# A relational table made inside the edge pass before it, with turned products and four tiles a bank

**Profiler page.** The page is one execution under the profiler, slowest core; times in us unless marked ns, Lnnn a source line. Parts: engine busy times, 40 slices in busy tenths (PEclk is TensorE's granted clock), DMA queues, the critical chain, the costliest instruction groups (busy, mean ns, idle before and its releaser), DMA issues. The chain is left out here.

```text
span 3228.9 us, 41391 instructions
## 1 busy us (share of the span) xinstructions
PE 2080.2 (64%) x11006; PEld 1783.1 (55%) x11006; DVE 1552.4 (48%) x4079; ACT 730.3 (23%) x1663; POOL 1449.4 (45%) x1504
## 2 busy tenths in 40 slices
PE   3365555562299249677777779577777532988970
PEld 2233333332289238666666668566666532888870
DVE  4566666657266665322222145222222442877873
ACT  1111111122155124100000034000000012777760
POOL 0677777720300400477777700677777423000006
PEclk9555555555599669755555589555555555999995
DMA  3333333321332115433333345333333334554544
GB/s 106 101 102 102 101 101 101 101 79 52 127 130 98 54 68 195 143 105 105 105 105 105 101 147 194 107 104 105 104 105 105 114 108 152 191 186 167 192 152 120
DMA packets 246332, 382.79 MB, mean 119 GB/s; under 512 B 48346, under 2 KB 188174, under 8 KB 245893
## 3 DMA queue, kind: packets, MB, share of 16 engines
q0 software_dynamic: 70704, 196.84, 20.9%
q1 hardware_dynamic: 175460, 184.21, 17.0%
HBM read 285.37 MB, written 96.18 MB: 118 GB/s over the span
## 5 line engine op out<-in xcount | busy, mean ns | idle before, releaser
L1027 PE MATMUL ep_ps<-ep_hot,ep_ring 128*128 128x32 f32 x3328 | 752.2, 402 | 316.9 <-DMA ep_ring<-rel_table,relI 215.7
L1008 POOL DMA_INDIRECT ep_ring<-rel_table,relI x832 | 788.1, 947 | 289.1 <-issue 289.1
L1027 PEld LDWEIGHTS ep_ps<-ep_hot,ep_ring 128*128 128x128 f32 x3328 | 725.3, 330 | 344.4 <-DVE ACC L1050 287.3
L1050 DVE TENSOR_TENSOR ACC<-ACC,ep_ps 128x64 f32 x832 | 184.7, 222 | 820.9 <-PE ep_ps L1027 739.0
L707 POOL DMA_INDIRECT ga_ring<-h_table,srcI x416 | 448.3, 1078 | 219.9 <-issue 219.9
L1449 PE MATMUL ex_py<-ex_w_lo,ex_h_hi 128*128 128x256 f32 x720 | 213.4, 296 | 18.0 <-DVE ex_h_lo L1568 17.2
L1449 PE MATMUL ex_ph<-ex_x_lo,ex_w_hi 128*128 128x256 f32 (+1 forms) x592 | 188.2, 318 | 29.4 <-ACT ex_h_hi L1514 18.9
L1450 PE MATMUL ex_py<-ex_w_hi,ex_h_lo 128*128 128x256 f32 x720 | 204.4, 284 | 0.0
L1451 PE MATMUL ex_py<-ex_w_hi,ex_h_hi 128*128 128x256 f32 x720 | 204.3, 284 | 0.0
L1739 DVE TENSOR_TENSOR rg_rows<-rg_p,rg_b 128x512 f32<-128x512 f32 x200 | 138.3, 691 | 116.9 <-PE rg_p L1708 116.9
L1513 ACT ACTIVATE ex_hT<-ex_ph,ex_b1c 128x256 f32<-128x256 f32 (+1 forms) x296 | 154.4, 521 | 173.6 <-PE ex_ph L1451 169.4
(11 more groups left out here) (328 smaller groups left out, 3501.8 us busy)
## 6 DMA issues: line engine op xcount, KB each, us to landing
rel_table<-rg_rows SPq DMA_DIRECT2D x50, 1024.0 KB
Y<-in_L_ffn_W SPq DMA_DIRECT2D x30, 1024.0 KB
Z<-in_L_ffn_W SPq DMA_DIRECT2D x30, 1024.0 KB
ep_ring<-rel_table,relI POOLq DMA_INDIRECT x832, 2.7
slots_in<-zrow SPq DMA_DIRECT2D x6, 2048.0 KB, 13.3
Y<-in_L_ffn_w SPq DMA_DIRECT2D x8, 1024.0 KB
Z<-in_L_ffn_w SPq DMA_DIRECT2D x8, 1024.0 KB
ga_ring<-h_table,srcI POOLq DMA_INDIRECT x416
```

The lines of the kernel that those rows point to most:

```text
L1008: pool.indirect_dma_start(ring[:, k, :], None, table, bass.IndirectOffsetOnAxis(index[:, tile:tile + 1], axis=0)).then_inc(s_g[k // 4], 16)
L1027: ins = nc.tensor.matmul(b[:, j * WIN:(j + 1) * WIN], ring[:, s * CK + k, j * P:(j + 1) * P], hot[:, s, k, :], start=True, stop=True)
L1050: dve.tensor_tensor(acc, acc, b.rearrange("p (j w) -> p j w", j=KD), ALU.add).then_inc(s_acc, 1)
```

**Timings so far.**

- median of 3 runs: 3234.99 us (3234.38 to 3235.67)
- the profiled execution's own time: 3230.61 us
- its span: 3228.9 us
- PE busy: 2080.2 us, 64%
- DVE busy: 1552.4 us, 48%
- ACT busy: 730.3 us, 23%
- POOL busy: 1449.4 us, 45%
- gathers of both edge passes: x832, 946 ns median, starts from 1330.5 to 2545.5 us

**Task.**

```python
def _rgcn_layer(x, W, b, src, dst, edge_type, num_nodes):
    xt = jnp.einsum('ni,rio->rno', x, W)          # 8 relations
    msg = jax.nn.relu(xt[edge_type, src] + b)
    return jax.ops.segment_sum(msg, dst, num_segments=num_nodes)
src, dst = (edge_index[0], edge_index[1])
h = _rgcn_layer(x, W0, b0, src, dst, edge_type, x.shape[0])
h = _rgcn_layer(h, W1, b1, src, dst, edge_type, x.shape[0])
```

**Modification.** The second table stage goes away as a stage of its own. In the first edge pass, from chunk 3 of 26 on, the engines also make node tile c - 3 of the second table: VectorE splits the tile out of `ACC` (both parts; the high part was a cast on GpSimd before), TensorE's six products for two relations stand between the products of four edge tiles and their transposes, VectorE adds the bias after its additions to `ACC`, ScalarE applies the relu, and SyncE stores the tile. Tiles 23 and 24 follow after the last chunk. The weights are loaded, rounded on ScalarE (chunk 1) and split on VectorE (chunk 2) inside the pass. The two layers now have a table each in HBM.

In both passes the products are turned: the 128 x 32 one-hots are stationary and the gathered rows (256 wide) move; four edge tiles fill the four partition groups of one PSUM bank. ScalarE copies a bank to SBUF, TensorE transposes it (two transposes for four tiles), and VectorE adds as before. `ACC` is zeroed by ScalarE instead of VectorE. The flag also counts lanes whose first target node lags the edge order too far for the schedule; two fewer SBUF tensors live through all stages (`Y` is allocated by stretches).

```diff
--- before.py
+++ after.py
@@ -46,6 +46,7 @@
 WIN = 32
+LAG = 3
 XQ = 5
...
+            step(dve.scalar_tensor_tensor(late[:], g.iotap[0:LANES, 0:1], -float(P // 2), tile_i[:, 0, 0:1], ALU.mult, ALU.add))
+            step(dve.tensor_scalar(late[:], late[:], -float(P // 2) * (2 * LAG - 2), None, ALU.is_lt))
+            step(dve.scalar_tensor_tensor(late[:], g.iotap[0:LANES, 0:1], 2.0 * SURE, late[:], ALU.is_lt, ALU.mult))
+            step(dve.tensor_tensor(ws[:], ws[:], late[:], ALU.add))
...
-def edge_pass(nc, g, table, index, layer):
+def table_chunks(eng, g, begin, body, last, again):
+    unsorted = eng.value_load(g.unsorted[0:1, 0:1], min_val=0, max_val=E)
+    begin(0, 0)
+    for c in range(2 * SLOTS):
+        body(c, c % SLOTS, c // SLOTS, True, c - LAG if c >= LAG else None, c > LAG)
+    with eng.Fori(0, (SURE - 1) // SLOTS - 2) as i:
+        for s in range(SLOTS):
+            body(i * SLOTS + (2 * SLOTS + s), s, i + 2, True, i * SLOTS + (2 * SLOTS + s - LAG), True)
+    for c in range((SURE - 1) // SLOTS * SLOTS, SURE):
+        body(c, c % SLOTS, c // SLOTS, c < SURE - 1, c - LAG, True)
+    last()
+    with eng.If(unsorted > 0):
+        begin(SURE, SURE % SLOTS)
+        for c in range(SURE, CHUNKS):
+            body(c, c % SLOTS, c // SLOTS, c < CHUNKS - 1, None, False)
+        again()
+def edge_pass(nc, g, layer):
     G4 = CK // 4
-    NBK = 6
-    PRE = 4 * NBK
+    R2 = NREL // 2
+    table, tables = g.Gtabs[layer], layer == 0
+    assert LAG == SLOTS and NT % SLOTS == 1
+    IN_PASS = SURE - LAG
+    stored = [len(range(s, NT, SLOTS)) for s in range(SLOTS)]
     with ExitStack() as ctx:
         sb = lambda n, s, d=F32: ctx.enter_context(nc.sbuf_tensor(f"ep{layer}_{n}", s, d))
         ring = sb("ring", [P, RING, D])
         hot = sb("hot", [P, SLOTS, CK, WIN])
-        ps = [ctx.enter_context(nc.psum_tensor(f"ep{layer}_ps{k}", [P, 512], F32)) for k in range(NBK)]
+        part = sb("part", [P, 2, D])
+        ps_A = [ctx.enter_context(nc.psum_tensor(f"ep{layer}_A{k}", [P, 512], F32)) for k in range(2)]
+        ps_B = [ctx.enter_context(nc.psum_tensor(f"ep{layer}_B{k}", [P, 512], F32)) for k in range(2)]
         s_turn = g.sem("ep_turn"); s_zero = g.sem("ep_zero")
         s_g = [g.sem(f"ep_gathered{k}") for k in range(RING // 4)]
-        s_hot = g.sem("ep_hot"); s_mm = g.sem("ep_products"); s_acc = g.sem("ep_added")
+        s_hot = g.sem("ep_hot"); s_mm = g.sem("ep_products"); s_cp = g.sem("ep_parts"); s_tp = g.sem("ep_turned"); s_acc = g.sem("ep_added")
+        if tables:
+            NW = KD * NREL
+            raw = g.Z[:, 0:NW, :]
+            w_hi = sb("w_hi", [P, KD, NREL, D], F32R); w_lo = sb("w_lo", [P, KD, NREL, D], F32R)
+            flat = lambda w, q: w[:].rearrange("p k r d -> p (k r) d")[:, q:q + 2, :]
+            b2 = sb("b2", [P, 2, D])
+            x_hi = sb("x_hi", [P, SLOTS, KD, P], F32R); x_lo = sb("x_lo", [P, SLOTS, KD, P], F32R)
+            rows = g.Z[:, 0:SLOTS * NREL, :].rearrange("p (s r b) d -> p s r (b d)", s=SLOTS, b=2)
+            ps = [ctx.enter_context(nc.psum_tensor(f"ep{layer}_r{k}", [P, 512], F32)) for k in range(R2)]
+            s_w = g.sem("ep_weights"); s_whi = g.sem("ep_w_hi"); s_wlo = g.sem("ep_w_lo")
+            s_xh = g.sem("ep_x_hi"); s_xl = g.sem("ep_x_lo"); s_rel = g.sem("ep_rel"); s_bias = g.sem("ep_bias"); s_relu = g.sem("ep_relu")
+            s_st = [g.sem(f"ep_stored{s}") for s in range(SLOTS)]
         block = ctx.enter_context(nc.Block())
+        def chunks(eng, begin, body, last, again):
+            if tables:
+                table_chunks(eng, g, begin, body, last, again)
+            else:
+                each_chunk(eng, g, begin, lambda c, s, i, more: body(c, s, i, more, None, False))
...
         @block.gpsimd
         def _(pool):
@@ -1003,56 +1068,198 @@
                     k = tile % RING
                     if tile % 4 == 0:
                         if tile >= RING:
-                            pool.wait_ge(s_mm, tile + 4 - RING)
+                            pool.wait_ge(s_mm, (tile - RING) // 4 + 1)
                         pool.sem_inc(s_turn, 1)
                     pool.indirect_dma_start(ring[:, k, :], None, table,
-                                            bass.IndirectOffsetOnAxis(index[:, tile:tile + 1], axis=0)).then_inc(s_g[k // 4], 16)
+                                            bass.IndirectOffsetOnAxis(g.relI[:, tile:tile + 1], axis=0)).then_inc(s_g[k // 4], 16)
             fetch(range(SURE * CK))
             with pool.If(unsorted > 0):
                 fetch(range(SURE * CK, T))
+        @block.sync
+        def _(sp):
+            if tables:
+                unsorted = sp.value_load(g.unsorted[0:1, 0:1], min_val=0, max_val=E)
+                for k in range(KD):
+                    sp.dma_start(raw[:, k * NREL:(k + 1) * NREL, :], g.rW1[:, k * P:(k + 1) * P, :].rearrange("r p o -> p r o")).then_inc(s_w, 16)
+                sp.dma_start(b2[:], bcast(g.rb1, 0, 2).partition_broadcast(P)).then_inc(s_w, 16)
+                for s in range(SLOTS):
+                    sp.dma_start(g.scrap[s:s + 1, :], g.zrow[0:1, :]).then_inc(s_st[s], 16)
+                out = g.Gtabs[1][0:ZERO_ROW, :].rearrange("(r n) d -> n r d", n=NP)
+                def store(t, s, u, n):
+                    sp.wait_ge(s_relu, u * R2 + R2)
+                    sp.dma_start(out[bass.ds(t * P, P), :, :], rows[:, s].rearrange("p a (b d) -> p (a b) d", b=2)).then_inc(s_st[s], 16)
+                with sp.Fori(0, NT // SLOTS) as i:
+                    for s in range(SLOTS):
+                        store(i * SLOTS + s, s, i * SLOTS + s, None)
+                store(NT - 1, 0, NT - 1, None)
+                with sp.If(unsorted > 0):
+                    anew(sp, store)
+                    for s in range(SLOTS):
+                        sp.wait_ge(s_st[s], 16 * (2 * stored[s] + 1))
+                for s in range(SLOTS):
+                    sp.wait_ge(s_st[s], 16 * (stored[s] + 1))
+        @block.scalar
+        def _(act):
+            for j in range(KD):
+                nc.scalar.activation(g.ACC[:, j, :].rearrange("p (a c) -> p a c", c=AW // 16), bcast(g.zrow[:, 0:AW // 16], 1, 16), ACT.Copy).then_inc(s_zero, 1)
+            def relu(s, u, r):
+                act.wait_ge(s_bias, u * R2 + (r + 1 + R2))
+                nc.scalar.activation(rows[:, s, r, :], rows[:, s, r, :], ACT.Relu).then_inc(s_relu, 1)
+            def copies(c, s, i, more, t, prev):
+                for k in range(G4):
+                    act.wait_ge(s_mm, c * G4 + (k + 1))
+                    act.wait_ge(s_tp, c * G4 + (k + 1))
+                    nc.scalar.activation(part[:, k % 2, :], ps_A[k % 2][:, 0:D], ACT.Copy).then_inc(s_cp, 1)
+                    if tables and isinstance(c, int) and c == 1:
+                        if k == 0:
+                            act.wait_ge(s_w, 16 * (KD + 1))
+                        for q in range(k * NW // G4, (k + 1) * NW // G4, 2):
+                            nc.scalar.activation(flat(w_hi, q), raw[:, q:q + 2, :], ACT.Copy).then_inc(s_whi, 1)
+                    if prev and k < 2:
+                        relu((s + SLOTS - 1) % SLOTS, t - 1, k + 2)
+                    elif t is not None and k >= 2:
+                        relu(s, t, k - 2)
+            def last():
+                for r in range(2, R2):
+                    relu((IN_PASS - 1) % SLOTS, IN_PASS - 1, r)
+                for t in range(IN_PASS, NT):
+                    for r in range(R2):
+                        relu(t % SLOTS, t, r)
...
+            chunks(act, lambda c, s: None, copies, last, again)
         @block.tensor
         def _(pe):
-            def products(c, s, i, more):
+            def rel(s, u, r):
+                if r == 0:
+                    pe.wait_ge(s_xl, u + 1)
+                pe.wait_ge(s_bias, u * R2 + (r + 1))
+                for k in range(KD):
+                    for x, m in ((x_lo, w_hi), (x_hi, w_lo), (x_hi, w_hi)):
+                        ins = nc.tensor.matmul(ps[r][:], x[:, s, k, :], m[:, k, 2 * r:2 * r + 2, :].rearrange("p r d -> p (r d)"),
+                                               start=(k == 0 and x is x_lo), stop=(k == KD - 1 and m is w_hi and x is x_hi))
+                ins.then_inc(s_rel, 1)
+            def products(c, s, i, more, t, prev):
                 pe.wait_ge(s_hot, c + 1)
-                for k in range(CK):
-                    grp = s * G4 + k // 4
-                    if k % 4 == 0:
-                        pe.wait_ge(s_g[grp], i * 64 + 64)
-                        pe.wait_ge(s_acc, c * CK + (k + 4))
-                    b = ps[grp % NBK][:, k % 4 * KD * WIN:(k % 4 + 1) * KD * WIN]
+                if t is not None and not prev:
+                    pe.wait_ge(s_wlo, NW // 2)
+                for k in range(G4):
+                    pe.wait_ge(s_g[s * G4 + k], i * 64 + 64)
+                    pe.wait_ge(s_cp, c * G4 + (k + 1))
+                    for j in range(4):
```

(177 more changed lines are left out.)

**Outcome.** New time over old: 0.9555, so faster.

The changed kernel takes 3090.93 us (3088.74 to 3093.09, 4 runs), the kernel before 3234.93 us: a ratio of 0.9555 (95% interval 0.9538 to 0.9571), 144.0 us less. The profiled execution took 3088.74 us, its span is 3087.0 us.

A forecast was written before the change was run, and what follows sets the result against it. GpSimd's issue of gathers was taken to bound the kernel where the change acts. Removed table time less tail and held-up gathers plus shorter ends, 167 - 27 - 8 + 4, gave a 136 us gain: 3099 us, range 3082 to 3130.

The forecast's parts named there:

- the tail: Between the passes: table products of tiles 23 and 24, split, bias, relu and the wait to the next gather cost about 27 us.
- the held-up gathers: First pass: VectorE splits and weight parts hold up gathers ten to fifteen times, part of a microsecond each, 8 us in all.
- The gathers' issue bounds the pass, so the table is free there: First pass: GpSimd issues a gather every 1.25 us, 5.0 us for four tiles; the 167 us of serial table time go.
- Turned products leave TensorE at 4.3 us of 5.0: First pass at 1.2 GHz: table products 2.56 us, turned products 1.1, transposes 0.6; table products fill the 0.59 us copy wait.
- The way in which it could have been slower: First pass: the in-order chain does not overlap, 6.6 us instead of 5.0 in 92 groups, costing 147 us; 3246 us; slower 0.03.
- The shorter end after the last landing returns 2 us a pass: End of both passes: less work after the last gather lands gives back 2 us a pass, 4 in the sum.

**Why the prediction was right.**

The forecast was 3099 us (3082 to 3130), and the kernel took 3090.93 us, from 3234.93. Its mechanism was the one that the chip showed; two costs, the tail and the held-up gathers, were put too high, and its account of what keeps TensorE out of the way was right in the outcome and incomplete in the reason. That the total came within 8 us is in part luck: those two costs were 10 us too high together, and changes outside the two passes, which no term held, cost 3.7 us more than they gave.

**The main cause.** Before, 167.1 us of serial table work stood between the first edge pass's last addition and the second pass's first gather. After the change 22.9 us stand there, and the pass that took the work in is no longer: 529.0 us against 528.6. The gap alone lost 144.2 us, and the whole profiled span 141.9; the other stretches together grew by 2.3 us. With the turned products kept and only the table put back as a stage of its own, the gap was 166.0 us again and the kernel took 3227.86 us, 4.75 us under the kernel before on the same chip. So the moved table is nearly all of the gain.

**"The gathers' issue bounds the pass, so the table is free there": right.** In 400 us of the pass 319 gathers start, 320 before. The sharpest evidence is the kernel that gathers only every second edge tile: its first pass, with all table work and stores, fell from 529.0 to 274.7 us. Nothing but the gathers held the pass at 5.0 us for four edge tiles. That it is their issue on GpSimd, and not the transfers, fits the rows: the gathers followed each other without a pause, about 1.25 us apart, at 105 and at 154 GB/s of traffic. The second pass stayed at 320 gathers in 400 us, as forecast.

**"Turned products leave TensorE at 4.3 us of 5.0": right at the 1.2 GHz level, but this was not the condition.** A group of the changed pass at 1.2 GHz:

```profile
1606.88 1.08 PE L1168 MATMUL ep_A<-ep_ring,ep_hot 128*32 128x256 f32 x8 [4.46 <-DMA ep_ring<-rel_table,relI]
...
1610.63 0.63 PE L1178 MATMUL ep_B<-ident,ep_part 128*128 128x128 f32 x2
1611.18 1.08 PE L1168 MATMUL ep_A<-ep_ring,ep_hot 128*32 128x256 f32 x8
```

The four tiles' products take 1.08 us, the two transposes 0.63, and the next group starts 4.30 us after this one. The transposes do not wait for ScalarE's copy, which they do for 0.58 us in the kernel that turns the products and keeps the separate table stage; so the table products fill that wait, as forecast. The forecast priced everything at 1.2 GHz; the granted clock in the pass was 0.81 on average. And with the products not turned, where the sum at 1.2 GHz is 6.0 us for four tiles and so above the gathers' 5.0, the kernel took 3091.14 us, the same as with turned ones. TensorE fell behind, worked without a pause, was granted 2.4 GHz, and needed 1.87 us for products that had taken 3.46. GpSimd never waited over 0.35 us between two gathers of that pass, so the ring of 48 gathered tiles held the difference meanwhile; how deep it must be for that was not tested. The Trainium skill, page "TensorE: Matmul & The Clock Gate", section "What's actually happening", says that the slow level is the default and that activity releases it. The traces agree: 0.50 in the passes without table products, 0.73 and 0.81 with them, 1.00 where TensorE was busy 95% of the time.

**The way in which it could have been slower** was given as groups of 6.6 us instead of 5.0 that cost 147 us. It supposed that product, copy, table products, transposes and additions do not overlap. In the rows above they do: 4.30 us for a group even at 1.2 GHz, and with half of the gathers left out the same chain ran in 2.6 us a group. A group of about that length came only from more TensorE work, in the kernel with unturned products (6.0 us at 1.2 GHz), and its pass was 531.8 us long, 2.8 us more than the changed kernel's. Half of that lies behind the last gather (8.95 us to the last addition instead of 7.55) and half in gathers that took a little longer.

**The tail: 27 us forecast, 22.9 measured.** The forecast had 20 us of table products for two node tiles at 1.2 GHz, 2 us of split, bias and relu and 7 us from the last relu to the next gather; that adds up to 29, and it took 27 for some rise of the clock. The order of work was as summed. The table products took 12.8 us, because after 3.6 us they started 0.22 us apart instead of 0.43; split, bias and relu 3.3 us; from the last relu to the first gather it is 6.8 us (6.4 before). So the products are the part that was put too high.

**Held-up gathers: 8 us forecast, about 2 measured; the mis-sized term.** In the attention layer's pass of the kernel before, a gather took 2.00 us instead of 0.95 beside this VectorE operation:

```profile
501.49 1.22 DVE L923 TENSOR_TENSOR ga_ring<-ga_ring 128x1024 f32<-128x1024 f32 x1
501.53 2.00 POOL L707 DMA_INDIRECT ga_ring<-h_table,srcI  x1 [0.30 <-issue]
```

The forecast counted ten to fifteen hold-ups in the changed pass, of a part of a microsecond each. The groups of GpSimd over each whole first pass, before and then after (busy us, mean ns, then the idle time before them):

```profile
L1008 POOL DMA_INDIRECT ep_ring<-rel_table,relI x416 | 394.3, 948 | 144.5 <-issue 144.5
```

```profile
L1073 POOL DMA_INDIRECT ep_ring<-rel_table,relI x416 | 396.0, 952 | 144.8 <-issue 141.1 <-PE ep_A L1168 3.7
```

All 416 gathers together are 1.7 us longer. The count was right and the price was not: 15 gathers of the changed pass took over 1.0 us, against 6 before, the longest of them 1.47 us, and the excess is 0.18 us each. Beside every one of them VectorE worked on SBUF operands: the one-hots (0.68 us, there before too), the low part of a tile (0.42 us) or a part of the weights (0.68 us). The high part takes 0.28 us, and the bias addition reads PSUM. The Trainium skill, page "SBUF — State Buffer", section "SBUF: two separate sides", describes a port pair that VectorE, in some operations (those with two SBUF inputs among them), and GpSimd lock for a whole instruction; the one that comes second waits. The 2.00 us gather and the fifteen fit it. That the lock is the cause was not tested; with operations of 0.3 to 0.7 us the hold-ups cost 1.7 us in the whole pass.

**"The shorter end after the last landing returns 2 us a pass": right in kind, 1.3 and 1.4 us measured.** From the start of a pass's last gather to its last addition it is 7.55 and 7.24 us, against 8.84 and 8.64 before.

**What no term held.** Two stretches moved where next to nothing was changed in the work itself. From the start to the first pass's first gather it is 3.6 us less, and in the three other changed programs 3.8 to 5.3 us less. The difference lies in the attention layer's pass, whose 416 gathers took 448.3 us together before and 442.8 after; why was not tested. The last layer, from its first load to the end, took 660.7 us before and 667.5 after. The waits of TensorE in the second mixture-of-experts stage, in the changed kernel and then in the one with unturned products (us in all, times, longest):

```profile
PE ex_ph L1656 <- issue: 10.4, 2, 5.2
```

```profile
PE ex_ph L1645 <- issue: 5.0, 1, 5.0
```

These are waits for nothing that the profile shows, two of 5.2 us and one of 5.0 us, and there is none of that length in the kernel before. The last layer took 667.5, 662.0 and 660.7 us in the three, and 667.7 us in the kernel with turned products and a separate table stage, which had two such waits again (10.5 us). So the long last layers go with two waits. But the waits do not simply add up: the stage itself took 434.9 us with two, 430.2 with one and 430.6 with none. Each figure is from one profiled execution, and what causes the waits was not tested. The Trainium skill, page "Runtime: NRT & Kernel Launch", section "Instruction fetch mechanics", says that a taken branch to code outside what the engine has fetched stalls it until the code is there; this stage branches by run-time values and its code lies elsewhere in the changed program, but no run here isolates that.

**What to carry to other kernels.**

Where one engine's issue rate bounds a stage and the next stage is serial work that needs only finished parts of its result, put that work inside, tile by tile with a lag, and judge its fit by the bound of the stage: here 144 us of 167 went away and the host stage grew by 0.4 us. Before shaping the products of the host stage to make room, price them at both clock levels: an engine that falls behind at 1.2 GHz stops pausing, and with a deep ring between the engines it may be granted the clock that brings it back. Here that cost 2.8 us in a pass of 529, and the kernel as a whole took the same time. To learn how far the bound lies above the rest, halve the bounding work alone and look at the stage's length: here it fell from 529.0 to 274.7 us.

**What the runs showed of the hardware.**

- TensorE's busy share alone does not tell its granted clock. The pass before the change was at 0.50 with TensorE busy 72% of the time, in bursts of 3.6 us with waits of 1.2 to 1.5 us between them (the rows below); the changed pass was at 0.81 with TensorE busy 62%. The share is itself shorter at the higher clock: for four edge tiles at 1.2 GHz the work is 3.6 us in the first and 4.3 us in the second, for every 5.0 us of gathers. More work did not mean more clock throughout: with 6.0 us it was 0.73, since TensorE came back to waiting for gathers and the clock fell again.

```profile
1602.74 3.62 PE L1027 MATMUL ep_ps<-ep_hot,ep_ring 128*128 128x32 f32 x16 [1.19 <-DVE ACC L1050]
1607.83 3.62 PE L1027 MATMUL ep_ps<-ep_hot,ep_ring 128*128 128x32 f32 x16 [1.47 <-DMA ep_ring<-rel_table,relI]
```

- A one-hot of 32 columns as the stationary operand makes four edge tiles' products cost 1.08 us at 1.2 GHz (0.64 at 2.4), against 3.6 us with the gathered rows stationary: TensorE's busy time in a pass fell from 289 to 141 us of 400.
- 154 GB/s of gathers and stores together in the changed pass, against 105 before, left the gathers' rate as it was (319 and 320 in 400 us). At 207 GB/s, with half the gathers left out and the rest of the work at twice the pace, the gathers of the pass followed each other 1.27 us apart instead of 1.25; in that pass the longer ones again stood beside VectorE operations on SBUF operands.
